# Causal attention: the products for the row maxima dealt out to the score groups by columns, not four to a group

**Trace summary.** How to read it: one execution, slowest core, us unless ns; L and a number is a source line. 1 busy time by engine, 2 the same in 40 slices (tenths; PEclk the granted TensorE clock), 3 DMA queues, 4 the chain that set the end, 5 groups by cost and what they waited for, 6 DMA issues and landing times. The chain is left out here.

```text
span 1399.4 us, 30218 instructions
## 1 busy us (share of the span) xinstructions
PE 1251.4 (89%) x10501; PEld 713.6 (51%) x10501; DVE 1107.0 (79%) x2921; ACT 930.4 (66%) x2469; POOL 744.3 (53%) x772
## 2 busy tenths in 40 slices
PE   4689999999999999638999999989989999997895
PEld 2323333333333433515666666656556666665663
DVE  5788888888888881457999999766589999998675
ACT  4526776777767776466888888732478888886334
POOL 1112122221222212339999999923399999998244
PEclk9859999999999998669999999999999999999998
DMA  4432111111111100301111111100012111111001
GB/s 107 124 101 71 50 55 44 39 37 53 53 44 39 38 6 3 104 8 31 40 44 29 30 31 32 32 1 1 16 24 52 32 32 32 33 32 24 1 16 45
DMA packets 35053, 55.44 MB, mean 40 GB/s; under 512 B 6978, under 2 KB 22732, under 8 KB 32588
## 3 DMA queue, kind: packets, MB, share of 16 engines
q1 hardware_dynamic: 34328, 53.37, 14.5%
q10 hardware_dynamic: 576, 0.15, 0.0%
HBM read 26.77 MB, written 8.39 MB: 25 GB/s over the span
## 5 line engine op out<-in xcount | busy, mean ns | idle before, releaser
L533 ACT ACTIVATE a_prob<-a_psE 128x512 f32<-128x512 f32 (+1 forms) x608 | 306.4, 583 | 147.9 <-PE a_psE L457 146.8
L443 PE MATMUL a_psM<-a_ks,a_qs 72*128 72x512 bf16 (+3 forms) x768 | 248.3, 343 | 10.9 <-DVE a_nm L619 3.7
L569 POOL TENSOR_SCALAR_AFFINE_SELECT a_prob<-a_prob 128x512 f32<-128x512 f32 x128 | 80.9, 634 | 327.9 <-ACT a_prob L533 326.5
L617 DVE CUSTOM_DVE_ANT_0 a_psM<-a_psM,mask_q 128x384 f32<-128x384 f32 (+3 forms) x512 | 242.2, 507 | 15.5 <-PE a_psM L443 15.0
L457 PE MATMUL a_psE<-a_qs,a_ks 84*128 84x512 bf16 (+3 forms) x768 | 240.7, 335 | 12.5 <-ACT a_prob L533 7.3
L1302 POOL TENSOR_TENSOR w_rn<-w_ssm,mhalf 128x16 f32<-128x16 f32 x64 | 214.5, 3352 | 48.0 <-DVE w_ssm L1401 32.6
L619 DVE TENSOR_REDUCE a_nm<-a_psM 128x1 f32<-128x512 f32 x256 | 175.6, 686 | 45.8 <-PE a_psM L443 45.8
L1193 ACT ACTIVATE w_prob<-w_psS,w_bias 128x128 f32<-128x128 f32 x512 | 179.8, 376 | 22.4 <-DVE w_bias L1427 22.4
L1292 POOL TENSOR_TENSOR w_t<-w_raw,w_sin 128x256 f32<-128x256 f32 x256 | 178.5, 729 | 0.0
L1297 POOL TENSOR_TENSOR w_rot<-w_t 128x1024 f32<-128x1024 f32 x64 | 150.9, 2358 | 8.8 <-issue 0.4
L457 PEld LDWEIGHTS a_psE<-a_qs,a_ks 84*128 84x128 bf16 x768 | 74.9, 99 | 151.8 <-ACT a_prob L533 70.4
(11 more groups left out here) (150 smaller groups left out, 2400.0 us busy)
## 6 DMA issues: line engine op xcount, KB each, us to landing
w_vb_<-w_v_ SPq DMA_DIRECT2D x128, 128.0 KB, 2.3
a_qs<-q_parts SPq DMA_DIRECT2D x16, 576.0 KB
a_ks<-k_parts SPq DMA_DIRECT2D x16, 576.0 KB
q_parts<-p_parts SPq DMA_DIRECT2D x24, 128.0 KB
k_parts<-p_parts SPq DMA_DIRECT2D x24, 128.0 KB
out_x<-x_sb SPq DMA_DIRECT2D x8, 256.0 KB, 2.3
a_qs<-a_nmT SPq DMA_DIRECT2D x32, 48.0 KB
w_wqkv<-in_wqkv SPq DMA_DIRECT2D x2, 768.0 KB, 7.6
```

The lines of the kernel that those rows point to most:

```text
L443: pe.matmul(out, qs[0:ROWS, g, j, i * P:(i + 1) * P], ks[0:ROWS, g, j, 512 * kc:512 * kc + n], start=True, stop=True).then_inc(m_ready, 1)
L533: act.activation(prob[G % NPROB][:, j - share + 1:j + 1, 0:w], psE[:, r % NRING, 0:share * w].rearrange("p (j n) -> p j n", j=share), ACT. ...
L617: dve.tensor_tensor_reduce(scores, scores, sb["mask_q"][:, 512 - n:512], -1.0, -3.0 * NEG, ALU.add, ALU.min, low).then_inc(m_read, 1)
```

**Starting point.**

| what | before |
|---|---|
| median of 3 (lowest to highest) | 1399.64 us (1396.19 to 1404.19) |
| profiled execution: own time, span | 1401.46 us, 1399.4 us |
| TensorE busy | 1251.4 us (89%) |
| VectorE busy | 1107.0 us (79%) |
| ScalarE busy | 930.4 us (66%) |
| mean granted TensorE clock | 0.95 of full speed |
| max units: matmuls L443 / their reductions L617 and L619 | 248.3 / 242.2 and 175.6 us |
| score groups: matmuls L457 / exponentials L533 | 240.7 / 306.4 us |
| products by the values L473 | 149.2 us |

**Computes.**

```python
x = L0_attn_x                                   # (4, 1024, 128) float32
def attn(x):                                    # 16 heads of 8, B = 4, S = 1024
    c_q, c_kv = x @ W_dq, x @ W_dkv
    Q, K, V = heads(c_q @ W_uq), heads(c_kv @ W_uk), heads(c_kv @ W_uv)
    scores = einsum('bqhd,bkhd->bhqk', Q, K) / sqrt(8)
    scores = where(causal, scores, -inf)
    return einsum('bhqk,bkhd->bqhd', softmax(scores), V).reshape(4, 1024, 128) @ W_o
x = x + layernorm(attn(layernorm(x)))
x = x + layernorm(two_window_attention_and_gated_mlp_layers(layernorm(x)))
return x
```

**Modification.** The number of units issued by the end of a group no longer grows by four. Each unit gets a weight, its columns plus 96, and each score group a weight, its columns per head plus 32. A table `PACED` is filled so that after each group the share of the units' weight that has been issued, counted from unit 60, follows the share of the groups' weight that is done. The lead of 32 units before the first group and the cap of 8 more units per group stay. At the boundary of two stages 12 units of the next stage have been issued, where 8 had been. The instructions, their sizes and the buffers are the same; only how many units stand in each group, and so their order on TensorE and the place of the attention outputs among them, is different.

```diff
@@ -299,12 +299,34 @@
 NM_A = sum(1 for i, _, _ in MAX_UNITS if i < 4)
 NSTAGE = B * NG
 AV_LAG = 2
-LEAD, FAST, SKEW = 32, 8, 24
+LEAD, FAST, AHEAD = 32, 8, 60
+UNIT_WORK = [min(512, (i + 1) * P - 512 * kc) + 96 for i, _, kc in MAX_UNITS]
+GROUP_WORK = [512 * (qc + 1) - max(512 * qc, kt * P) + 32 for qc, kt in EXP_GROUPS]
+
+
+def unit_work(n):
+
+    return n // NMU * sum(UNIT_WORK) + sum(UNIT_WORK[:n % NMU])
+
+
+def paced_units():
+
+    counts, n = [], LEAD
+    for G in range(-1, NSTAGE * NGR):
+        done = (G + 1) // NGR * sum(GROUP_WORK) + sum(GROUP_WORK[:(G + 1) % NGR])
+        most = min(NSTAGE * NMU, LEAD + FAST * (G + 1))
+        while n < most and (unit_work(n) - unit_work(AHEAD)) * sum(GROUP_WORK) < done * sum(UNIT_WORK):
+            n += 1
+        counts.append(n)
+    return counts
+
+
+PACED = paced_units()
 
 
 def max_until(G):
 
-    return max(0, min(NSTAGE * NMU, LEAD + min(FAST * (G + 1), SKEW + HG * (G + 1))))
+    return PACED[min(G + 1, NSTAGE * NGR)] if G >= -1 else 0
 
 
 def max_group(u):
```

**Forecast.** VectorE was taken to bound the causal attention. Gains of 1.2 and 0.4 us against a new 0.9 us wait: net 0.7 us per stage, some 15 stages, about 10 us, 8 us likeliest: 1391 us, 8 in 10 between 1377 and 1406.

**After the run.** Run time went up by 1.2%.

The changed kernel takes 1416.47 us (median of 4 runs, 1414.67 to 1418.38) against 1399.35 us (4 runs, 1396.19 to 1404.19): the ratio is 1.0122, 95% interval 1.0098 to 1.0145. It is 17.1 us slower. The profiled executions took 1415.74 us (span 1413.7) and 1401.46 us (span 1399.4), so they are 14.3 us apart.

The account below looks back on a forecast made before the run.

Parts of the forecast that it names:

- the balance of VectorE's time in a stage: Causal attention: VectorE's work per 28.9 us stage unchanged, its waits for max units net 0.7 us less.
- VectorE is the fullest engine, its work in a stage stays the same, and time can come only from its waits.: Causal attention: VectorE busy 34.56 of 40 us; only its three visible waits, 3.4 us per stage together, can give time.
- The wait of 1.48 us in the full groups: Full groups: five or six units instead of four keep VectorE's ring full, so this wait shrinks by about 1.2 us.
- The wait of 0.98 us behind the values of group 11: Wait after short units: units of 384 columns now stand there, fewer per group, giving 0.4 us back.
- A new wait of about 0.9 us: Group before the preceding values: the short units move there and open a wait of about 0.9 us.
- The wait of 0.90 us behind the values of group 3: Third visible VectorE wait in a stage: stays at 0.90 us.
- A run of values was said to take up to 1.71 us.: Products by the values hold TensorE up to 1.71 us, while VectorE lives on at most four units in its ring.
- The way to a slower kernel: Short groups of two or three units idle VectorE behind every values run: 0.7 us more per stage, about 1410 us.

**Why the prediction was wrong.**

The main cause of the 17.1 us is how the units fall in groups 8 to 11 of each stage. (A unit is a product whose row maxima VectorE reduces out of a ring of four PSUM buffers; a group is a set of score products with 512 to 128 columns, groups 8 to 11 having 512, 384, 256 and 128; the values are the products that TensorE issues in one run after each odd group, while no new unit reaches VectorE.) The change put 5, 6, 3 and 1 units there and started them four units further on, so that the small units of 128 and 256 columns stand just ahead of the 1.93 us of values that follow group 9. VectorE had 7.72 us of work in these groups (8.24 before) and they took 9.94 us (9.33 before); the other eight groups together took 19.80 us (19.57 before). Dealing by columns in these four groups alone, with the counts 6, 6, 3, 1 and the rest as before, made the kernel 28.7 us slower (1428.27 us); dealing by columns in the other eight groups alone made it 11 us faster (1388.20 us); and the whole change moved back by four units took 1393.99 us against 1416.47.

The step that failed is the balance of VectorE's time in a stage. The prediction had its waits for TensorE shrink by 0.7 us and its work stay the same. The waits grew by 0.50 us and its busy time by 0.36 us, and a stage is 0.84 us longer (the 0.50 us counts waits above 0.2 us; all idle time grew by 0.48). The terms one by one:

- **VectorE is the fullest engine, its work in a stage stays the same, and time can come only from its waits.** The waits do set most of it: in six kernels a stage is 25.2 to 25.6 us plus the sum of VectorE's waits for TensorE (28.90 with 3.61 us of waits, 29.74 with 4.11, 30.58 with 4.98, 28.30 with 3.15). But the work did not stay the same: VectorE's busy time rose from 25.14 to 25.50 us. That term was put at nothing.
- **The wait of 1.48 us in the full groups was to shrink by 1.2 us.** It fell to 0.66 us, by 0.82, two thirds of the forecast. The mechanism was right: with five units in most full groups VectorE is busy for 10.69 of 11.38 us there (8.81 of 10.58 before), and TensorE's waits for ScalarE's buffers fell from 57.7 to 27.8 us. Five or six units were forecast; the full groups of this part got 5, 5, 5 and 4.
- **The wait of 0.98 us behind the values of group 11 was to give back 0.4 us.** It stayed at 0.96 us. The units there do have 384 columns instead of 256, but only four of them stand between two runs of values of 1.93 and 1.71 us that begin 3.29 us apart. I counted the columns of the last four units ahead of a run of values and took it for granted that VectorE still had all four to do. It had started on them the moment they came, because the run before had emptied its ring.
- **A new wait of about 0.9 us was to open behind the values of group 9.** It did, and is 1.20 us.
- **The wait of 0.90 us behind the values of group 3 was to stay.** It grew to 1.29 us. Groups 2 and 3 now hold five units instead of eight, but that alone is not the reason: with the same five units there and no shift by four units the wait was 0.96 us. What the shift does to it stays open.
- **A wait of 0.25 us behind the values of group 5 was left out.** It is gone after the change. So the waits changed by -0.82 - 0.02 + 1.20 + 0.39 - 0.25 = +0.50 us, where -1.2 - 0.4 + 0.9 = -0.7 us was forecast.
- **A run of values was said to take up to 1.71 us.** That is the run after groups 3 and 11. The runs after groups 7 and 9 take 1.93 us, and took as long before (1.92 us at 354.94). The sum does not use the figure.
- **The way to a slower kernel** was named as short groups that leave VectorE idle behind every run of values, 0.7 us more per stage, about 1410 us. The price came near the 0.84 us, the way only in part: VectorE waits longer behind the values of groups 3 and 9, but not of 7 and 11, and 0.36 us of the 0.84 are not waits.
- **Not foreseen: 0.46 us in a single small instruction.** The step that merges the two halves of the maxima took 0.63 us in the median (0.175 before). It now begins just as GpSimd masks a block, and ends when GpSimd does. VectorE, GpSimd and TensorE after the change, and the merge before it:

```profile
331.15 0.63 DVE L646 TENSOR_TENSOR a_nm<-a_nm 128x16 f32<-128x16 f32 x1
331.71 0.28 DVE L639 CUSTOM_DVE_ANT_0 a_psM<-a_psM,mask_q 128x128 f32<-128x128 f32 x1
```

```profile
331.12 0.64 POOL L591 TENSOR_SCALAR_AFFINE_SELECT a_prob<-a_prob 128x512 f32<-128x512 f32 x1 [12.96 <-ACT a_prob L555]
```

```profile
332.11 0.53 PE L465 MATMUL a_psM<-a_ks,a_qs 72*128 72x128 bf16 x2 [0.49 <-DVE a_nm L639]
```

```profile
357.06 0.17 DVE L624 TENSOR_TENSOR a_nm<-a_nm 128x16 f32<-128x16 f32 x1
```

  331.15 + 0.63 and 331.12 + 0.64 are both within 0.02 us of 331.77. In the kernel with 6, 6, 3, 1 units in its last groups the same merge starts at 338.74, takes 0.49 us and ends at 339.23, 0.03 us after the end of GpSimd's mask, begun at 338.57, which takes 0.63 us. The merge reads two SBUF tensors; the other reductions, which read PSUM, kept their durations. The Trainium skill, GPSIMD Engine Reference, Specifications, has GpSimd's SBUF interfaces as shared with VectorE, with contention for VectorE instructions that have two SBUF inputs; the trace agrees.

  The delay is passed on to TensorE. VectorE reduces the next small unit only after the merge (331.71 to 331.99), this frees the buffer that TensorE's next unit needs, and TensorE, which has idled for 0.49 us, goes on at 332.11; the 1.93 us of values stand behind that. So nearly all of these 0.49 us may be due to the merge. The trace has it at 0.63 or 0.64 us in 14 stages: 14 times 0.46 us, some 6 us of the 17.1 us, is an estimate, as no run had the change without this collision. It can't be the whole cause. Four units to a group, only shifted by four, lost 8 us with a merge of 0.18 us; and with 6, 6, 3, 1 units the long merge begins when TensorE has all its units ahead of the values issued but the last, so it delays none of them.
- **Not foreseen: three stages in which the clock fell.** The profile after has three slices of 10 us with a granted clock of 0.83 (at 300, 360 and 510 us); the kernel before has none from 120 to 530 us. In each of the three stages the run of values that follows group 9 was slow. In the second:

```profile
360.00:370.00 10.00, 9.21 (x61) 3.27 (x60) 6.62 (x30) 4.18 (x9) 3.32 (x8) 0.83 0.10 40
```

```profile
363.26 3.54 PE L495 MATMUL a_psO<-a_prob,v_all 128*32 128x512 f32 x16
```

  3.54 us instead of 1.93, and such a stage takes 31.39 instead of 29.74 us: 1.65 us, three times over 5.0 us of the 15.2 us between the two traces. From 363.20 to 366.90 us the granted clock is 0.54, so close to the lower of its two levels (1.2 GHz). Just before, TensorE had idled for VectorE (0.28 and 0.49 us), but it did so in the other stages too, and there the clock stayed. The kernel with 6, 6, 3, 1 units, in which TensorE idles for 1.25 us there in a stage, had one such stage (35.04 instead of 30.58 us); the other traces of kernels with unsplit values had none from 140 to 530 us, though with the shift alone TensorE idles there for 0.58 us in every stage. These are single executions, so that the idle time of TensorE brings the clock down is argued, not shown.

What is left open is how the loss in groups 8 to 11 divides between the waits behind the values, the long merge and the fallen clock, and how much of it is due to the length of the runs of values. When these were cut in two in both kernels, the one of before took 1411.41 us and the changed one 1419.86 us. The distance halved, but neither got faster: the waits broke up into shorter ones, and TensorE waited more for ScalarE.

**What to carry to other kernels.**

Work that feeds an engine through a ring of a few buffers has to be placed against the stretches in which nobody feeds it. For each long run of other work on the feeding engine, ask how much work the ring really holds when it begins, and let it be the largest pieces: with four units of 512 columns ahead of the 1.92 us of values VectorE did not wait behind them in the kernel before, with four of 128 columns ahead of them (the shift alone) it waited 1.50 us. Equal shares per group, of whatever measure, say nothing about that. Moving the same dealing by four places was worth 22 us here, dealing by columns 5 to 11 us at the best places. When a plan of many small waits is changed, measure part by part of the period: the loss sat in a part that I had counted as gaining.

**What the hardware showed that was not expected.**

- A VectorE instruction of 16 columns with two SBUF inputs took 0.63 or 0.49 us instead of 0.175, and ended within 0.03 us of the GpSimd instruction that was running when it began.
- A stage repeats to hundredths of a microsecond: between 390 and 510 us the waits after the change are 0.65 or 0.66, 1.19 or 1.20, 0.95 or 0.96 and 1.29 us in every stage.
- Runs of values cut in two gained nothing. A run for two full groups takes 1.93 us; issued in two runs, each for one group and up to 1.07 us long, they let VectorE wait about as long in sum (3.25 us a stage against 3.61), and TensorE waits 9.3 us in 330 for the copy of the outputs, where it waited 0.5 us before.
